# Splitting the first loads and the first layer norm, and reading the landed counts earlier, in a graph layer with a mixture of experts

### What does this kernel compute?

```python
def reference(x, adj, ...):
    def _L0_gnn_ref(x, adjacency, epsilon, W1, b1, rms_weight, W2, b2):
        neighbor_sum = jnp.einsum('bnm,bmd->bnd', adjacency, x)
        agg = epsilon * x + neighbor_sum
        h = jnp.einsum('bnd,dh->bnh', agg, W1) + b1
        h = jax.nn.silu(_rmsnorm(h, rms_weight))
        return jnp.einsum('bnh,hd->bnd', h, W2) + b2
    def _L0_ffn_ref(x, Wg, bg, W1, b1, W2, b2):
        gate_scores = jnp.einsum('bsd,ed->bse', x, Wg) + bg
        topk_scores, topk_idx = jax.lax.top_k(gate_scores, 2)
        topk_probs = jax.nn.softmax(topk_scores, axis=-1)
        combine = jnp.sum(topk_probs[..., None] * jax.nn.one_hot(topk_idx, 8, dtype=x.dtype), axis=-2)
        for e in range(8):
            h = jax.nn.relu(jnp.einsum('bsd,hd->bsh', x, W1[e]) + b1[e])
            y = jnp.einsum('bsh,dh->bsd', h, W2[e]) + b2[e]
            out = out + combine[..., e:e + 1] * y
        return out
    x = x + _L0_gnn_ref(_layernorm(x), adj, ...)   # x: 8 x 1024 x 128, adj: 8 x 1024 x 1024
    return x + _L0_ffn_ref(_layernorm(x), ...)     # H = 512, 8 experts, 2 per token
```

### What was edited?

The first batch of x is loaded in two halves, and the statistics, the factors and the normalisation of the first batch are each done by halves, with semaphores of their own. The first half of group 0's adjacency is issued behind them; the second half, the constants and the rest only after the first half of x has landed. The constants are reordered: bias, gate and norm constants stand before W2, which is loaded behind the adjacency of group 1; the gate's weights and epsilon (9 columns) are loaded by ScalarE's queue at the start. The second batch of x is loaded ahead of group 1's adjacency. TensorE's M(0) to M(3) of group 0 need only the first halves. The seven stores of empty rows move from the start to the places behind the adjacency loads of groups 6 to 12. In the second part SyncE reads the landed counts (four reads) at tile 50 instead of 70, and the counts of the half (four more) at tile 52 instead of after the loads of the low parts. (EARLY is 44, NTILE is 71.)

```diff
--- before.py
+++ after.py
@@ -25,7 +25,7 @@
 
 
 def const_columns(D, H, E):
-    return columns_of((("W1", H), ("b1", H), ("W2", H // P * D), ("b2", D), ("bg", E), ("rms", H // P), ("Wg", E),
+    return columns_of((("W1", H), ("b1", H), ("b2", D), ("bg", E), ("rms", H // P), ("W2", H // P * D), ("Wg", E),
                        ("eps", 1)))
 
 
@@ -100,6 +100,7 @@
         W1_hi = sb("W1_hi", [P, H], FP32R)
         W1_lo = sb("W1_lo", [P, H], FP32R)
         at_col, NCONST = const_columns(D, H, E)
+        W2_AT = at_col["W2"].start
         consts = sb("consts", [P, NCONST])
         W1_raw, b1s, b2s, bgs, rmsT, WgT, epss = [consts[:, at_col[n]] for n in ("W1", "b1", "b2", "bg", "rms", "Wg", "eps")]
         W2s = consts[:, at_col["W2"]].rearrange("p (c d) -> p c d", d=D)
@@ -200,9 +201,15 @@
         h_bank = (ps_h[0], ps_h[1], ps_t[0], ps_t[1])
 
         s_x0 = sem("x0_in")
+        s_x0b = sem("x0_second_half_in")
+        s_eps = sem("eps_and_gate_in")
+        s_head = sem("first_half_of_first_adjacency_in")
+        s_mv1a = sem("first_half_of_ln1_stats_ready")
+        s_rs1a = sem("first_half_of_ln1_rstd_ready")
         s_xr = sem("x_rest_in")
         s_adj = [sem(f"adj_in_sem{i}") for i in range(2)]
         s_const = sem("const_in")
+        s_W2 = sem("W2_in")
         s_F1 = sem("expert_W1_in")
         s_F2 = sem("expert_W2_in")
         s_fb = sem("expert_biases_in")
@@ -361,19 +368,23 @@
                 wait(sp, s_mm, g - 1)
                 sp.dma_start(adj_in[g % 2][:, :, :], adjT[g]).then_inc(s_adj[g % 2], 16)
 
-            sp.dma_start(x_all[:, 0:TPB, :], x_t[:, 0]).then_inc(s_x0, 16)
-            sp.dma_start(consts[:, :], consts_in[:, :]).then_inc(s_const, 16)
-            load_group(0)
+            sp.dma_start(x_all[:, 0:GT, :], x_t[:, 0, 0:GT]).then_inc(s_x0, 16)
+            sp.dma_start(x_all[:, GT:TPB, :], x_t[:, 0, GT:TPB]).then_inc(s_x0b, 16)
+            sp.dma_start(adj_in[0][:, 0:GT, :], adjT[0][:, 0:GT, :]).then_inc(s_head, 16)
+            sp.wait_ge(s_x0, 16)
+            sp.dma_start(adj_in[0][:, GT:TPB, :], adjT[0][:, GT:TPB, :]).then_inc(s_adj[0], 16)
+            sp.dma_start(consts[:, 0:W2_AT], consts_in[:, 0:W2_AT]).then_inc(s_const, 16)
+            sp.dma_start(x_all[:, TPB:2 * TPB, :], x_t[:, 1]).then_inc(s_xs, 16)
             load_group(1)
-            sp.dma_start(x_all[:, TPB:2 * TPB, :], x_t[:, 1]).then_inc(s_xs, 16)
+            sp.dma_start(consts[:, W2_AT:NCONST - 1 - E], consts_in[:, W2_AT:NCONST - 1 - E]).then_inc(s_W2, 16)
             sp.dma_start(x_all[:, 2 * TPB:NT, :].rearrange("p (b t) d -> p b t d", t=TPB), x_t[:, 2:B]).then_inc(s_xr, 16)
             sp.wait_ge(s_made, 1)
-            for n in range(SPARE):
-                r = E * R + n * TILE
-                sp.dma_start(slots[r:r + TILE, :].rearrange("(p j) c -> p j c", j=J),
-                             pad_rows[:, :, :]).then_inc(s_pads, 16)
             for g in range(2, NG):
                 load_group(g)
+                if 6 <= g < 6 + SPARE:
+                    r = E * R + (g - 6) * TILE
+                    sp.dma_start(slots[r:r + TILE, :].rearrange("(p j) c -> p j c", j=J),
+                                 pad_rows[:, :, :]).then_inc(s_pads, 16)
                 if g == 2:
                     sp.dma_start(W1e[:, :, 1, :].bitcast(FP32), F1T[:, :, :]).then_inc(s_F1, 16)
                 elif g == 3:
@@ -437,9 +448,11 @@
             counts = []
 
             def load(t, k):
-                if t == NTILE - 1:
+                if t == EARLY + 6:
                     sp.wait_ge(s_landed, 1)
                     counts.append(landed_counts(0, MIN_LOW))
+                elif t == EARLY + 8:
+                    counts.append(landed_counts(2, MIN_LOW))
                 if 30 <= t < 30 + E and t % 2 == 0:
                     if t == 30:
                         sp.wait_ge(s_tail, 1)
@@ -455,10 +468,9 @@
             results_landed(counts[0])
             for n in range(NCH):
                 sp.dma_start(low_part_in[n], parts_t[:, 0, n * CH:(n + 1) * CH, :]).then_inc(s_low[n], 16)
-            of_half = landed_counts(2, MIN_LOW)
             for k in range(4):
                 sp.wait_ge(s_W1cur[k], 16 * ((NTILE + 3 - k) // 4))
-            results_landed(of_half)
+            results_landed(counts[1])
             load_high(range(FIRST_HALF))
             of_all = landed_counts(1, MIN_REAL)
             results_landed(of_all)
@@ -549,9 +561,13 @@
             def step(g, par, b):
                 def M(m):
                     if m == 0:
-                        pe.wait_ge(s_xn, 2 * b + 2)
+                        pe.wait_ge(s_xn, 2 * b + 1)
                         pe.wait_ge(s_epsadd, g + 1)
                         wait(pe, s_agg, g - 1)
+                    elif m == GT:
+                        pe.wait_ge(s_xn, 2 * b + 2)
+                        if g == 0:
+                            pe.wait_ge(s_adj[0], 16)
                     ins = pe.matmul(ps_agg[par][:, :], xn[b % 2][:, m, :], adj_in[par][:, m, :],
                                     start=(m == 0), stop=(m == TPB - 1))
                     if m == TPB - 1:
@@ -583,6 +599,8 @@
                 if has(g, 1):
                     if g == 1:
                         pe.wait_ge(s_const, 16)
+                        pe.wait_ge(s_eps, 16)
+                        pe.wait_ge(s_W2, 16)
                     second_layer(g - 1, (0, 1))
                 if has(g, 2):
                     rank(g - 2)
@@ -699,6 +717,7 @@
         @block.scalar
         def _(act):
 
+            act.dma_start(consts[:, NCONST - 1 - E:NCONST], consts_in[:, NCONST - 1 - E:NCONST]).then_inc(s_eps, 16)
             act.wait_ge(s_made, 1)
             act.activation(share[0][:, 0:1], zeros[:, 0:1], ACT.Silu).then_inc(s_warm, 1)
 
@@ -708,7 +727,11 @@
                 act.activation(W1e[:, e, 0, :], W1e[:, e, 1, :].bitcast(FP32), ACT.Copy).then_inc(s_wTa, 1)
 
             def normalise(b, half):
-                if half == 0:
+                if b == 0 and half == 0:
+                    act.wait_ge(s_rs1a, 1)
+                elif b == 0:
+                    act.wait_ge(s_rs1, 1)
+                elif half == 0:
                     act.wait_ge(s_rs1, b + 1)
                     wait(act, s_mm, 2 * b - 2)
                 for j in range(half * GT, (half + 1) * GT):
@@ -851,7 +874,7 @@
 
         @block.gpsimd
         def _(pool):
-            order = Order(pool, s_pool, 6)
+            order = Order(pool, s_pool, 9)
             order.step(0)
             pool.memset(ident[:, :], 0.0)
             pool.memset(minus_half[:, :], -0.5)
@@ -884,7 +907,7 @@
 
             order.link(pool.memset(pad_rows[:, :, ID:ID + 1].bitcast(I32), NOWHERE))
             pool.memset(both_pad := both[:, GT:GT + 1, :], 0.0).then_inc(s_made, 1)
-            pool.wait_ge(s_const, 16)
+            pool.wait_ge(s_eps, 16)
             pool.wait_ge(s_ident, 1)
             pool.tensor_scalar(eps_ident[:, :], ident[:, :], epss[:, 0:1], 1.0, ALU.mult, ALU.mult).then_inc(s_epsid, 1)
             def inv_sqrt(square_, eps_, scratch, result, n, s_done):
@@ -892,19 +915,21 @@
                 order.link(pool.tensor_tensor(scratch, square_, eps_[:, 0:n], ALU.add))
                 pool.tensor_tensor(result, scratch, minus_half[:, 0:n], ALU.pow).then_inc(s_done, 1)
 
-            def ln1_factors():
-
-                order.link(pool.tensor_tensor(ve1[:, :], mv1[:, :, 1], ln_eps[:, :], ALU.add))
-                order.link(pool.tensor_tensor(rstd1[:, :], ve1[:, :], minus_half[:, :], ALU.pow))
-                order.link(pool.tensor_tensor(ve1[:, :], mv1[:, :, 0], rstd1[:, :], ALU.mult))
-                pool.tensor_tensor(shift1[:, :], zeros[:, :], ve1[:, :], ALU.subtract).then_inc(s_rs1, 1)
+            def ln1_factors(ts, s_done):
+
+                order.link(pool.tensor_tensor(ve1[:, ts], mv1[:, ts, 1], ln_eps[:, ts], ALU.add))
+                order.link(pool.tensor_tensor(rstd1[:, ts], ve1[:, ts], minus_half[:, ts], ALU.pow))
+                order.link(pool.tensor_tensor(ve1[:, ts], mv1[:, ts, 0], rstd1[:, ts], ALU.mult))
+                pool.tensor_tensor(shift1[:, ts], zeros[:, ts], ve1[:, ts], ALU.subtract).then_inc(s_done, 1)
 
             def x_plus_b2(b):
                 xv = x_all[:, bass.ds(b * TPB, TPB), :] if not isinstance(b, int) else x_all[:, b * TPB:(b + 1) * TPB, :]
                 pool.tensor_tensor(xv, xv, b2s[:, None, :].broadcast_to([P, TPB, D]), ALU.add).then_inc(s_xb, 1)
 
+            pool.wait_ge(s_mv1a, 1)
+            ln1_factors(slice(0, GT), s_rs1a)
             pool.wait_ge(s_mv1, 1)
-            ln1_factors()
+            ln1_factors(slice(GT, TPB), s_rs1)
             order.end()
             fills = [0]
 
@@ -944,7 +969,7 @@
                 inv_sqrt(ss[:, :], rms_eps, rms_var[:, :], rms_rstd[:, :], GT, s_rms)
 
             def step(g, par, b):
-                order.step((g + 1) * 6)
+                order.step((g + 1) * 9)
```

(21 more changed lines are left out.)

### What does the profiler show before the change?

How to read it: one execution, slowest core, us unless ns; L and a number is a source line. 1 busy time by engine, 2 the same in 40 slices (tenths; PEclk the granted TensorE clock), 3 DMA queues, 4 the chain that set the end, 5 groups by cost and what they waited for, 6 DMA issues and landing times.

```text
span 576.5 us, 13027 instructions
## 1 busy us (share of the span) xinstructions
PE 533.1 (92%) x3642; PEld 442.2 (77%) x3642; DVE 354.8 (62%) x1185; ACT 290.7 (50%) x779; POOL 409.8 (71%) x666
## 2 busy tenths in 40 slices
PE   1999999999999999999689999999999999999963
PEld 0477666677766777666589999999999999999930
DVE  2558596896968789578656556654444444444464
ACT  3355654556564563744465455455545455554401
POOL 5223778787887879868757677888878776676640
PEclk9999999999999999899989999999999999999997
DMA  8999244544325455131356566677777766676798
GB/s 363 343 385 381 75 150 158 180 174 154 123 114 176 179 178 176 51 157 34 133 185 235 198 230 235 237 280 266 252 271 256 261 239 243 239 256 242 239 412 366
DMA packets 40518, 127.17 MB, mean 221 GB/s; under 512 B 7775, under 2 KB 19808, under 8 KB 38272
## 3 DMA queue, kind: packets, MB, share of 16 engines
q1 hardware_dynamic: 31232, 108.88, 52.1%
q0 software_dynamic: 8640, 16.93, 8.8%
q10 hardware_dynamic: 576, 0.53, 0.3%
HBM read 61.19 MB, written 24.02 MB: 148 GB/s over the span
## 4 chain that ended last, share of the span: by engine, by line
PE 50%; POOL 18%; DMA 9%; issue 9%; ACT 4%; SPq 4%; DVE 3%; POOLq 0%; ACTq 0%; DVEq 0%
PE ps_y L663 12%; POOL slots L926 9%; PE ps_agg L555 6%; PE ps_y L533 5%; PE ps_g L663 5%; DMA adj_in<-slots 4%; POOL x_all L919 3%; PE ps_t L546 3%; PE ps_agg L633 2%; PE ps_agg L632 2%; PE ps_h L636 2%; PE ps_h L632 2%; PE ps_h L633 2%; PE ps_agg L636 2%; DMA expert_w<-parts 2%
## 5 line engine op out<-in xcount | busy, mean ns | idle before, releaser
L993 POOL DMA_INDIRECT parts<-adj_in x142 | 138.8, 978 | 59.8 <-ACT adj_in L832 38.1
L926 POOL DMA_INDIRECT slots<-rows,dest x128 | 132.0, 1032 | 24.3 <-issue 23.3
L555 PE MATMUL ps_agg<-adj_in,xn_both 128*128 128x512 f32 x256 | 128.1, 608 | 12.8 <-ACT xn_both L715 12.8
L832 ACT ACTIVATE adj_in<-adj_in,share 128x128 f32<-128x128 f32 x142 | 49.5, 395 | 117.9 <-issue 94.2
L663 PE MATMUL ps_y<-W2e,adj_in 128*128 x768 | 93.8, 275 | 0.0
L663 PEld LDWEIGHTS ps_y<-W2e,adj_in 128*128 128x128 f32 x768 | 89.7, 192 | 0.0
L1234 DVE TENSOR_TENSOR xe_split<-ps_t,xe_split 128x256 fp32r<-128x256 f32 x71 | 30.0, 423 | 69.7 <-ACT xe_split L787 67.2
L555 PEld LDWEIGHTS ps_agg<-adj_in,xn_both 128*128 128x128 f32 x256 | 45.0, 194 | 36.0 <-issue 33.2
L533 PEld LDWEIGHTS ps_y<-consts,siluT 128*128 128x128 f32 x480 | 57.0, 192 | 7.4 <-issue 7.4
L724 ACT ACTIVATE hn<-hb 128x512 f32<-128x512 f32 x64 | 39.7, 621 | 42.8 <-DVE hb L1059 42.7
L533 PE MATMUL ps_y<-consts,siluT 128*128 128x128 f32 x480 | 58.9, 277 | 0.0
(11 more groups left out here) (194 smaller groups left out, 1125.5 us busy)
## 6 DMA issues: line engine op xcount, KB each, us to landing
wcur<-expert_w SPq DMA_DIRECT2D x71, 578.0 KB
adj_in<-in_adjT SPq DMA_DIRECT2D x16, 2048.0 KB, 8.8
adj_in<-slots SPq DMA_DIRECT2D x71, 130.0 KB
expert_w<-parts SPq DMA_DIRECT2D x8, 512.0 KB, 10.3
out<-x_all SPq DMA_DIRECT2D x8, 512.0 KB, 6.7
x_all<-in_x SPq DMA_DIRECT2D x1, 3072.0 KB, 22.6
parts<-adj_in POOLq DMA_INDIRECT x142
expert_w<-in_F1T SPq DMA_DIRECT2D x1, 2048.0 KB, 19.4
```

The source lines that it names most:

```text
L555: ins = pe.matmul(ps_agg[par][:, :], xn[b % 2][:, m, :], adj_in[par][:, m, :], start=(m == 0), stop=(m == TPB - 1))
L832: ins = act.activation(ye[ku][:, j, :], yb[ku % 2][:, j, :], ACT.Copy, scale=share[ku][:, j:j + 1])
L926: pool.indirect_dma_start(out=slots, out_offset=bass.IndirectOffsetOnAxis(ap=dest[q % 2][:, c, j:j + 1], axis=0), in_=rows[q % 2][:, c, j, ...
L993: pool.indirect_dma_start(out=parts, out_offset=bass.IndirectOffsetOnAxis(ap=goes[u % 8][:, j, :], axis=0), in_=ye[ku][:, j, :], in_offset ...
```

### How fast was the old version?

| | before |
|---|---|
| median of 3 runs | 580.68 us (579.52 to 583.72) |
| the profiled execution: time / span | 578.57 us / 576.5 us |
| PE busy | 533.1 us, 92% |
| DVE / ACT / POOL busy | 62% / 50% / 71% |
| mean granted TensorE clock | 0.985 |
| GpSimd's last setup memset ends | 4.48 us |
| first matmul starts | 12.77 us |
| load of all constants, landed | 6.34 us (842.5 KB) |
| group 0's adjacency | DVE adds epsilon to it at 11.27 us |
| last results of the experts landed | 553.26 us |
| rate of all transfers in the last two of 40 slices (14.4 us each) | 412 and 366 GB/s |

### What was expected?

TensorE, busy 92% of the span, was taken to bound the kernel. The terms, -4.0 at the head, -2.0 at the tail and +1.4 for the mid-stream reads, summed to -4.6, so 576.0 us, between 573.0 and 579.3.

### What happened to the run time?

Faster: a run takes 0.63% less time than it did.

| | before | after |
|---|---|---|
| median | 578.70 us (576.36 to 583.72, 17 runs) | 575.11 us (572.79 to 577.73, 17 runs) |
| ratio | | 0.9937, 95% interval 0.9914 to 0.9959 |
| profiled execution: time / span | 578.57 / 576.5 us | 577.26 / 575.5 us |
| PE busy | 533.1 us | 532.9 us |
| mean granted clock | 0.985 | 0.983 |

The change makes the kernel 0.6% faster, 3.6 us by the medians; 4.6 were forecast. The two profiled executions differ by 1.0 us only. They show well where time is won and lost, less well how much of it an average run keeps.

A forecast was written before the change was run, and what follows sets the result against it.

The forecast's parts named there:

- the head: Start of the kernel: first matmul 4.0 us earlier, a shift expected to last to the end, -4.0 us.
- the moved reads: Count reads moved to tiles 50 and 52: +1.4 us there against -2.0 us at the end of the kernel.
- the tail: End of the kernel: last row load and low parts no longer late, earlier loads end earlier, -2.0 us in all.
- The first matmul: Group 0: epsilon made by about 5.1 us, four tiles normalised, TensorE starting at about 8.8 us, 4.0 earlier.
- by 6.3 us: Group 0: 1.5 MB of x and half adjacency landed by then at some 400 GB/s, epsilon added 0.9 later.
- TensorE's work is unchanged, so the shift should last to the end.: Whole TensorE stream: the earlier first matmul kept through to the end, -4.0 us.
- The order of loads: Groups 0 to 2: late adjacency might starve TensorE; with mid-stream reads stalling more than thought, about 582 us.
- the way to the other side: Strongest case against the forecast: loads starve TensorE in groups 0 to 2 and mid-stream reads stall more, about 582 us.
- The reads at tiles 50 and 52: Mid-stream on SyncE's queue: two row loads delayed alike, about 0.7 us each, +1.4 us.
- The sum: Whole kernel: -4.0 - 2.0 + 1.4 = -4.6 us, so 576.0 us.

### Why was the prediction right, and where its terms were off?

The outcome was as forecast: faster, by less than 1%. The measured ratio is 0.9937 (0.9914 to 0.9959), 3.6 us by the medians, where 4.6 us and 576.0 us in all were named. That the total came so close is partly luck: of its two parts the head gained about what was named, helped by 1.3 us from an effect that the forecast didn't have, and the moved reads with what they do for the tail were forecast to gain 0.6 us and lost about 1.3.

**The main cause** is the new head. With the head changed and the landed counts read where they were read before, the kernel took 574.5 us, 0.9918 of before (0.9894 to 0.9942). With the counts read sooner and the old head it took 579.95 us, 1.0022 (0.9994 to 1.0049). The two multiply to 0.9940, which is the measured 0.9937 within the noise. So the whole gain is the head's, and moving the reads brought nothing, at most a small loss. By the trace of the new head alone, 1.3 of the 2.9 us that it leads by at expert tile 49 come from a moved instruction fetch of GpSimd, told below; the other 1.6 are what is left of the earlier first matmul.

**The first matmul, forecast at 8.8 us in place of 12.8.** It came at 8.9 us in the trace of the change. The mechanism was right: epsilon loaded by itself, factors and normalisation for four tiles (GpSimd's power 1.04 us in place of 1.67, ScalarE 1.65 in place of 3.19). The step that failed is the landing of x and half the adjacency "by 6.3 us". It landed at 7.9 us there, and at 9.1 to 9.4 in five other traces of the new head, with the first matmul at 10.2 to 10.5. The adjacency, and no longer the normalisation, releases TensorE. In those five traces all eight tiles were normalised by 10.5 us, so that starting on four of them saved 0.3 us at most there. The rate was not what was missing, 364 GB/s from 4 to 8 us in the trace of the change; a transfer ends with its slowest part. With every load that SyncE issues behind it held back until it had landed it still came at 9.2 us: thirteen of its sixteen parts were in by 6.8 us, 0.5 behind the forecast, and the last three at 8.8.

**"TensorE's work is unchanged, so the shift should last to the end."** It didn't last as it was, it was changed twice. From the first matmul to group 1 the lead shrank from 3.9 to 2.8 us, 0.7 of it since TensorE now had to wait for group 1's adjacency. Between groups 3 and 4 it grew by 1.3 us, by something the forecast had no term for: a stall of 2.3 us in GpSimd, at a fetch of its instructions, vanished once the program had more instructions ahead of it and the fetch fell into a wait. Ten empty memsets added to the old kernel took the stall away too, in one trace. The two errors nearly cancel, and a lead of 4.3 us at tile 49 was close to the forecast 4.0 in the one trace, while three other traces of the new head had 2.4 to 2.9. That closeness is luck.

**The order of loads** was named as the way to the other side, "the adjacency of group 1 behind constants and second x". TensorE did wait for that adjacency, 0.7 us in the trace of the change and 1.5 with the reads back in their old places, but the lead outlasted it. The other order was worse. With that adjacency put ahead of the second x, the start of group 1 slipped from 20.6 to 23.5 us, since DVE's program has the statistics of the second x ahead of the addition of epsilon. As DVE's program stands, the second x has to come first; with DVE's order changed as well it might not, which wasn't tried.

**The reads at tiles 50 and 52, forecast to "cost about 0.7 us each", 1.4 in all.** This was the term sized worst. In the trace of the change they cost 5.2 us: 1.1 at tile 50, 2.3 at tile 52, and 1.6 at tile 53, which ran at half clock after the stall. The step taken too lightly is the slack. A row load lands 1.7 us before its use (issued at 459.9, some 2.0 on its way, used at 463.6), and four reads lengthen SyncE's round by 2.5 to 2.7 us. That gives 0.8 to 1.0 us the first time, 1.1 by the trace. But SyncE itself needs 2.97 us for a tile (0.62 from row load to weight load, 2.35 to the next row load) out of TensorE's 3.42, so the slack grows back by only 0.45 us in a tile. Two tiles later four more reads found about 1 us of it, and that row load happened to take 2.9 us to its use and not 2.0: 2.3 us late. With the eight reads spread, one for each tile, the first two were hidden and the stream still lost 3.0 us by tile 58. The Trainium skill ("DMA: Bandwidth & Descriptors", section "Latency and other measured facts") gives about 600 ns as the floor of such a read; the traces don't agree. The eight loads of the counts took 0.27 to 0.72 us, 0.47 in the median, and the spread ones 0.26 to 0.46; with the register operations behind each, four reads came to the 2.5 to 2.7 us.

**The tail, forecast as -2.0 us.** Right: 0.8 at tile 70, which is no longer late, and 1.0 behind it (35.9 us from tile 70 to the end before, 34.9 after). With the reads moved alone it was 0.8 and 1.6. The last results landed at 552.95 us in place of 553.26, so the gain is in the loads ahead of them, as forecast.

**The sum.** By the profiled pair it is 4.3 - 5.2 + 0.8 + 1.0 = 1.0 us. By the medians it is 3.6, and the pair seems to understate the change. With the reads moved alone the ratio shows a loss of 1.3 us, where its trace, with half clock after the second stall as in the trace of the change, has 2.6 behind tile 49. The mean granted clock of the timed runs speaks for that stretch being rarer than in the two traces: one more in every run would lower it by 0.003, and it was 0.9856 with the reads moved alone (10 runs) beside 0.9862 before (21 runs). With the first half of the adjacency loaded alone, where TensorE stalled for 4.1 us and half clock followed, it was 0.9815 (10 runs) beside 0.9853 before (19 runs). This is an indication and no count.

Open: what made two or three packets of the first adjacency take 1.5 to 1.8 us in five traces and none in the sixth; and how much of the head's gain the halving and the small load for epsilon each bring, which weren't tried apart.

### What carries over to other kernels?

Before work is moved into a queue that feeds the bottleneck ahead of time, compare two numbers: the slack of its loads, which one delay eats, and the queue's own cycle against the consumer's, which says how fast it comes back. Here 1.7 us and 2.97 of 3.42 us would have shown that eight reads don't fit into three or into eight tiles in a row, while at the end a pause hurts only once. One read lengthened SyncE's round by 0.8 to 1.3 us and two tiles give back 0.9, so a read in every second tile might fit, by this estimate; it wasn't tried.

When a head is shortened, follow every engine's program order up to the second stage: an earlier first matmul is kept only if the next operands, and what stands ahead of them on each engine, come earlier too. And where two kernels differ by about a microsecond at a place the change doesn't touch, look for an instruction fetch in a gap marked "issue" before explaining it.

### What did the hardware show that was not expected?

- GpSimd stood still for 2.3 us at one fetch of instructions, and ten unrelated memsets earlier in its program removed that (0.2 us): the fetch went from 57.8 to 43.9 us, and no stall stood there.
- A 1 MB load with nothing issued behind it, and only two loads of x ahead of it on its queue, landed 7.4 us after its issue. Its last 0.17 MB took 2.7 us. The Trainium skill ("DMA: Bandwidth & Descriptors", section "Why a DMA increments its semaphore by 16 and not by 1") says that the up to 16 engines of a transfer finish independently and the semaphore counts them all; the trace agrees: thirteen of the sixteen end writes of 4 bytes were out by 6.8 us, the last three at 8.8, and the wait ended at 9.2.
- Idle times of 2.0 to 4.4 us on TensorE were followed by a granted clock of 0.50 for 3.4 us in four traces (at tile 52 with the moved reads, and at group 1 where its operands came late), each worth about 1.6 us on top of the stall. An idle time of 1.9 us at 396.6 us in the trace of the change was followed by none. In the old kernel such a stretch came in group 13 after 5 us in which TensorE was busy 4.07, behind idle times of 0.6 and 0.4 us; the changed kernel has the same two idle times at that place and kept the full clock.
